# Shared expert A: all first products from rounded parts, the label arithmetic cut into pieces between them

## The chip, the cores and the metric

One Trainium2 chip, all 8 cores, one launch. Each core takes 8 of the 64 batch items (64 tokens of 256 values each, so 512 tokens) and all weights; the cores exchange nothing. The time is device microseconds of the slowest core.

## The reference, cut

```python
def _dense(x, wi_, wo_):
    return jax.nn.relu(x @ wi_) @ wo_
s0 = _dense(x, swi[0], swo[0])            # x: 64 x 64 x 256, swi: 256 x 1024, swo: 1024 x 256
s1 = _dense(x, swi[1], swo[1])
wi_sel, wo_sel = wi[type_label], wo[type_label]      # one of 5 experts per batch item
h = relu(einsum('bsd,bdf->bsf', x, wi_sel)); eo = einsum('bsf,bfd->bsd', h, wo_sel)
gate_in = concatenate([eo[:, 0], s0[:, 0], s1[:, 0]], -1)
w = softmax(relu(gate_in @ g1) @ g2, -1)
out = x + eo * w0 + s0 * w1 + s1 * w2
```

All of it is in float32.

## The kernel before, in words

Three dense layers run over each core's tokens: shared expert A (`swi[0]`, `swo[0]`), shared expert B, and the routed experts, for which the 8 batch items are sorted by label into six jobs (two of two items, four of one). `DC` = 2 halves of the contraction over 256, `FC` = 8 chunks of 128 of the 1024 hidden values.

Nearly all matmuls of A and B take three products in place of a plain float32 one. An operand `w` is cut into `w_hi` (ScalarE copies it to the type float32r: `upper`, line 568) and `w_lo` = `w` - `w_hi` (VectorE: `lower`, line 675), and hi x hi + lo x hi + hi x lo are summed in PSUM. `x_hi`, `x_lo` are the same for the input, `h_hi`, `h_lo` for the hidden values (`take`, line 537, on ScalarE; `low`, line 659, on VectorE). `PIECES` lists the column ranges of weights that are cut, in order; `w_hi_done` and `w_lo_done` count them. The list starts with the pieces of A's first weights, `A_WI`; the halves of A's second weights, `A_WO`, follow.

The first two of A's eight hidden chunks are the exception (`PLAIN` = 2): `x_raw` and `raw_A[0]` go into TensorE as they are, as soon as they have landed. To that end the columns of these chunks lie in front, by halves of the contraction, and are loaded in two pieces of 128 KB. TensorE then runs `hidden_A(f)` (x times a chunk of `swi[0]`, into one of four banks `hid`) and `project_A(f)` (that hidden chunk times `swo[0]`, into `out_bank`), then the routed units and B, in an order written out by hand. A chunk can overwrite a `hid` bank when its ReLU (`hid_taken`) and its low part (`h_lo_done`) have been taken (`hid_free`).

Each engine has its own program, written out in order; an engine waits on semaphores and nothing behind a waiting instruction passes it. The loads come from three queues: SyncE's (x half 0, weights 0, x half 1, weights 1, 2, 3, 4, then `swo[0]` in two halves), ScalarE's (`meta`: labels and a table of constants), GpSimd's (12 gathers of routed weights by expert number, 1 MB each). Seven of these gathers wait only for `rows_named`, the end of 15 small VectorE operations on the labels: `count_labels`, `choose_duos`, `choose_twins`, `name_rows`, each waiting for the one before (`chained`). `rank_batches` and `fill_places` finish the sorting later and release the copies into `xs_raw`, which the routed matmuls read; the first of these are `hidden_twins(TWINS1, ...)` (line 384), which also need the gathered first weights of jobs 2 and 3, gathers one and two.

One warm-up matmul on a tile of ones (`WARMUP`) runs ahead of everything.

Of the kernel before, what the change touches and what calls it, by code (L numbers as in the profile page):

```python
# [7 lines left out]
F32 = mybir.dt.float32  # L8
F32R = mybir.dt.float32r
I32 = mybir.dt.int32  # L10
ALU = mybir.AluOpType
# [3 lines left out]
P = 128  # L15
# [5 lines left out]
DC, FC = D // P, F // P  # L21
WCOL = DC * F
K3 = 1 + NSH
H = WCOL // 2
Q = H // 2
# [10 lines left out]

PLAIN = 2
LAG = 4
# [3 lines left out]
HIDS = 4  # L42
WARMUP = 1
FOUR = FC // 2
# [42 lines left out]

WIA_ENDS = (0, PLAIN * P, 2 * PLAIN * P, H, H + Q, WCOL)


def wiA_col(f, c):

    return (c * PLAIN + f) * P if f < PLAIN else (f * DC + c) * P


def build(nc):
# [14 lines left out]
    with ctx:  # L111
# [6 lines left out]
        def sem(name):  # L118
            return ctx.enter_context(nc.semaphore(name))
# [46 lines left out]
        x_loaded = [sem(f"x_loaded{c}") for c in range(DC)]  # L166
        wiA_loaded, woA_loaded = [sem(f"wiA_loaded{i}") for i in range(5)], [sem(f"woA_loaded{i}") for i in range(2)]
        wB_loaded = [sem("wiB_loaded"), sem("woB_loaded")]
# [20 lines left out]

        PIECES = [(raw_A[0], *home[0], a, b) for a, b in zip(WIA_ENDS[2:-1], WIA_ENDS[3:])]  # L190
        for src, to in ((raw_A[1], home[1]), (raw_job[0][1], home[0]), (raw_job[1][1], home[1]), (raw_B[0], home[2]), (raw_B[1], home[0])):
            PIECES += [(src, *to, 0, H), (src, *to, H, WCOL)]
        A_WI, (A_WO, DUO1_WO, DUO2_WO, B_WI, B_WO) = 0, range(3, len(PIECES), 2)

# [20 lines left out]
        def _(sp):  # L215
            def load_wiA(i):
                a, b = WIA_ENDS[i:i + 2]
                sp.dma_start(raw_A[0][:, a:b], block_of(swi_in[0], a, b)).then_inc(wiA_loaded[i], 16)  # L218
# [5 lines left out]
            load_wiA(3)  # L224
            load_wiA(4)
            for i in range(2):
# [26 lines left out]
        def _(pool):  # L253
# [22 lines left out]

            pool.wait_ge(hid_full, PLAIN)
            pool.wait_ge(w_lo_done, A_WI + 3)
            gather(1, 1)
# [19 lines left out]
        def _(pe):  # L299
# [15 lines left out]
            def hidden_A(f):  # L315
                pe.wait_ge(x_lo_done, DC)
                pe.wait_ge(w_lo_done, A_WI + f // 2)
                hidden_split(f, f * DC * P, *home[0], 0, TOK)
# [6 lines left out]
            def project_A(f):  # L325
                pe.wait_ge(w_lo_done, A_WO + 1 + f // FOUR)
                pe.wait_ge(h_lo_done, splits_to(f))
                for k in range(BLOCKS):
                    for i, (h, w) in enumerate(((h_hi, home[1][0]), (h_lo, home[1][0]), (h_hi, home[1][1]))):
                        mm = pe.matmul(A_to[k], h[:, f, k * P:(k + 1) * P], w[:, f * D:(f + 1) * D],  # L330
                                       start=(f == 0 and i == 0 and k % 2 == 0), stop=(f == FC - 1 and i == 2), skip_group_check=True)
                mm.then_inc(a_used, 1)
# [98 lines left out]
            for _ in range(WARMUP):  # L431
                pe.matmul(hid[HIDS - 1][:, :], ones[:, :], ones[:, 0:1].to_broadcast([P, 512]), start=True, stop=True)

            for c in range(DC):
                pe.wait_ge(x_loaded[c], 16)
                pe.wait_ge(wiA_loaded[c], 16)
                for f in range(PLAIN):
                    o = wiA_col(f, c)
                    mm = pe.matmul(hid[f][:, :], raw_A[0][:, o:o + P], x_raw[:, c, :], start=(c == 0), stop=(c == DC - 1),  # L439
                                   skip_group_check=True)  # L440
                    if c == DC - 1:
                        mm.then_inc(hid_full, 1)
            hidden_A(2)
            hidden_A(3)
            hidden_A(4)
            project_A(0)
            hidden_A(5)
            hidden_A(6)
# [87 lines left out]
        def _(act):  # L536
# [5 lines left out]
            def relu_A(f):  # L542
                take(f, h_hi[:, f, :], hid[f % HIDS][:, :])
# [24 lines left out]
            def upper(k):  # L568
                src, hi, _, a, b = PIECES[k]
                act.activation(hi[:, a:b], src[:, a:b], ACT.Copy).then_inc(w_hi_done, 1)  # L570
# [16 lines left out]
            act.activation(warm[:, :], ones[:, 0:1], ACT.Exp).then_inc(warmed, 1)  # L587
            for c in range(DC):
                act.wait_ge(x_loaded[c], 16)
                act.activation(x_hi[:, c], x_raw[:, c], ACT.Copy).then_inc(x_hi_done, 1)  # L590
            for i in range(3):
                act.wait_ge(wiA_loaded[2 + i], 16)
                upper(A_WI + i)
            relu_A(0)
            relu_A(1)
# [62 lines left out]
        def _(dve):  # L658
# [93 lines left out]
            def name_e_rows():  # L752
# [5 lines left out]
                dve.tensor_scalar(row_to[:, :], row_f[:, 1, :], table[:, T_TOKEN:T_TOKEN + 1], None, ALU.add).then_inc(e_rows_named, 1)  # L758

            count_labels()  # L760
            choose_duos()
            choose_twins()
            name_rows()
            for c in range(DC):
                dve.wait_ge(x_hi_done, c + 1)
                dve.tensor_tensor(x_lo[:, c], x_raw[:, c], x_hi[:, c].bitcast(F32), ALU.subtract).then_inc(x_lo_done, 1)
            for i in range(3):
                lower(A_WI + i)
            low_A(0)
# [111 lines left out]
```

## Time and profile before

| | |
|---|---|
| median of 3 runs | 101.13 us (92.19, 101.13, 102.02) |
| the profiled execution | 92.89 us |
| its span on the slowest core (core 3) | 90.8 us |
| spans of the 8 cores | 89.6 to 90.8 us |
| TensorE busy | 83.0 us (91%), 536 matmul records |
| VectorE, ScalarE, GpSimd busy | 39.9, 34.5, 20.0 us |
| moved by DMA | 20.40 MB |

The span runs from the first to the last instruction; 92.89 - 90.8 = 2.09 us lie outside it. A plain float32 matmul appears as two records in the trace (the one warm-up shows as x2, the four plain products as x8), one of the three rounded ones as one record. Rows are of core 3 unless another core is named.

### The profile page before, as it was taken

How to read it: one execution, taken by the hardware profiler on the slowest of the kernel's cores; microseconds unless marked ns; L12 is line 12 of the kernel's file. 1: busy time of each engine (PE TensorE's matmuls, PEld its weight loads, DVE VectorE, ACT ScalarE, POOL GpSimd, SP SyncE). 2: the span in 40 equal slices, each digit the busy share in tenths (PEclk: the TensorE clock that was granted, in tenths of full speed). 3: DMA queues.
4: the chain of work that ended last, by engine and by line, in shares of the span. 5: the costliest groups of instructions: out<-in, count | busy, mean ns of one | idle time of the engine just before them, and what ended most of it. 6: DMA issues, size and time to landing. Idle time of an engine off the chain costs nothing.

```text
span 90.8 us, 1378 instructions; the slowest of 8 cores (89.6 to 90.8 us)
## 1 busy us (share of the span) xinstructions
PE 83.0 (91%) x536; PEld 64.5 (71%) x536; DVE 39.9 (44%) x77; ACT 34.5 (38%) x57; POOL 20.0 (22%) x27
## 2 busy tenths in 40 slices
PE   5499991999999999999999999999999999999930
PEld 2134680989339999867999349866688899689930
DVE  0289645985700001830348305358444352108940
ACT  4423819425340404831283254977243420020000
POOL 1005887307674000004803200400400000000000
PEclk9999999999999999999999999999999999999998
DMA  1969999999999989999999949998012400000053
GB/s 45 285 142 310 312 349 334 332 343 350 357 318 354 318 332 365 332 321 339 332 347 318 338 179 188 283 323 311 9 58 78 153 0 0 7 0 0 0 166 65
DMA packets 5462, 20.40 MB, mean 225 GB/s; under 512 B 976, under 2 KB 2384, under 8 KB 3664
## 3 DMA queue, kind: packets, MB, share of 16 engines
q0 software_dynamic: 1920, 13.11, 42.0%
q1 hardware_dynamic: 3120, 6.89, 26.0%
q10 hardware_dynamic: 416, 0.32, 1.1%
q8 instruction: 4, 0.07, 0.3%
q14 instruction: 2, 0.02, 0.0%
HBM read 19.27 MB, written 1.05 MB: 224 GB/s over the span
## 4 chain that ended last, share of the span: by engine, by line
PE 78%; DMA 10%; SPq 3%; DVE 2%; ACT 1%; issue 1%
PE hid L311 17%; PE out_bank L330 13%; DMA raw<-swo_in 10%; PE hid L365 8%; PE job_bank L425 8%; PE hid L400 8%; PE out_bank L349 7%; PE job_bank L380 7%; PE job_bank L349 6%; SPq L218 2%; PE hid L412 2%; DVE home_lo L678 1%; ACT home_hi L570 1%; PE job_bank L496 1%; SPq L221 1%
## 5 line engine op out<-in xcount | busy, mean ns | idle before, releaser
L678 DVE TENSOR_TENSOR home_lo<-raw,home_hi 128x1024 fp32r<-128x1024 f32 (+1 forms) x13 | 14.1, 1100 | 9.2 <-ACT home_hi L570 9.1
L661 DVE SCALAR_TENSOR_TENSOR h_lo<-hid,h_hi 128x512 fp32r<-128x512 f32 x18 | 12.1, 688 | 11.2 <-ACT h_hi L540 11.2
L540 ACT ACTIVATE h_hi<-hid 128x512 fp32r<-128x512 f32 x18 | 10.4, 596 | 11.9 <-PE hid L311 9.2
L570 ACT ACTIVATE home_hi<-raw 128x1024 fp32r<-128x1024 f32 (+1 forms) x13 | 12.1, 956 | 3.7 <-DMA raw<-swo_in 2.0
L311 PE MATMUL hid<-x_hi,home_hi 128*128 128x512 f32 x28 | 11.7, 417 | 0.0
L330 PE MATMUL out_bank<-home_hi,h_hi 128*128 128x256 f32 x32 | 9.4, 294 | 1.8 <-DVE home_lo L678 1.8
L311 PE MATMUL hid<-x_lo,home_hi 128*128 128x512 f32 x28 | 11.0, 392 | 0.0
L311 PE MATMUL hid<-x_hi,home_lo 128*128 128x512 f32 x28 | 10.9, 390 | 0.0
L330 PE MATMUL out_bank<-home_hi,h_lo 128*128 128x256 f32 x32 | 9.0, 282 | 0.0
L330 PE MATMUL out_bank<-home_lo,h_hi 128*128 128x256 f32 x32 | 9.0, 282 | 0.0
L258 POOL DMA_INDIRECT raw<-wo_in,row_of x6 | 5.6, 941 | 14.9 <-PE job_bank L425 13.5
L661 DVE SCALAR_TENSOR_TENSOR duo_lo<-hid,duo_hi 128x512 fp32r<-128x512 f32 x2 | 1.4, 692 | 16.0 <-ACT duo_hi L540 16.0
L258 POOL DMA_INDIRECT raw<-wi_in,row_of x6 | 6.6, 1102 | 7.9 <-DVE row_of L729 6.5
L330 PEld LDWEIGHTS out_bank<-home_hi,h_hi 128*128 128x128 f32 x32 | 6.1, 190 | 3.1 <-DVE home_lo L678 2.2
L296 POOL DMA_INDIRECT e_rows<-unit_out,row_to x4 | 4.3, 1068 | 17.3 <-ACT unit_out L576 17.0
L365 PE MATMUL hid<-xs_raw,raw 128*128 128x128 f32 x64 | 7.7, 276 | 0.0
L365 PEld LDWEIGHTS hid<-xs_raw,raw 128*128 128x128 f32 x64 | 7.4, 192 | 0.4 <-issue 0.4
L425 PE MATMUL job_bank<-raw,h_plain 128*64 128x256 f32 x64 | 7.3, 382 | 0.0
L400 PE MATMUL hid<-raw,xs_raw 128*64 128x512 f32 x32 | 7.3, 598 | 0.0
L439 PE MATMUL hid<-x_raw,raw 128*128 128x512 f32 x8 | 5.7, 875 | 1.2 <-DMA raw<-swi_in 1.2
L311 PEld LDWEIGHTS hid<-x_hi,home_hi 128*128 128x128 f32 x28 | 5.3, 189 | 1.4 <-issue 0.6
L425 PEld LDWEIGHTS job_bank<-raw,h_plain 128*64 128x64 f32 x64 | 4.4, 137 | 2.5 <-issue 0.4
(103 smaller groups left out, 137.4 us busy)
## 6 DMA issues: line engine op xcount, KB each, us to landing
raw<-swo_in SPq DMA_DIRECT2D x2, 512.0 KB, 9.8
raw<-swi_in SPq DMA_DIRECT2D x1, 1024.0 KB, 9.6
raw<-swo_in SPq DMA_DIRECT2D x1, 1024.0 KB, 7.6
raw<-swi_in SPq DMA_DIRECT2D x3, 256.0 KB, 5.9
g_sb<-g_in SPq DMA_DIRECT2D x1, 768.0 KB, 9.0
x_raw<-x_in SPq DMA_DIRECT2D x2, 256.0 KB, 3.8
xs_raw<-xt_in SPq DMA_DIRECT2D x1, 512.0 KB, 11.3
e_out<-e_rows SPq DMA_DIRECT2D x1, 512.0 KB, 4.3
```

Of the source, the lines that this page charges most:

```text
L258: pool.indirect_dma_start(raw_job[j][i][:, :], None, w, bass.IndirectOffsetOnAxis(row_of[:, j:j + 1], 0)).then_inc(gathered[j][i], 16)
L311: mm = pe.matmul(hid[q % HIDS][:, 0:n], w[:, o:o + P], x[:, c, x0:x0 + n], start=(c == 0 and i == 0), stop=(c == DC - 1 and i == 2))
L330: mm = pe.matmul(A_to[k], h[:, f, k * P:(k + 1) * P], w[:, f * D:(f + 1) * D], start=(f == 0 and i == 0 and k % 2 == 0), stop=(f == FC - 1 ...
L349: mm = pe.matmul(B_to[k], h[:, f, k * P:(k + 1) * P], w[:, f * D:(f + 1) * D], start=(f == 0 and i == 0), stop=(f == FC - 1 and i == 2))
L365: mm = pe.matmul(hid[q % HIDS][:, g * PT:(g + 1) * PT], raw_job[j][0][:, o:o + P], xs_raw[:, c, x0:x0 + PT], start=(g == 0 and c == 0), st ...
L380: mm = pe.matmul(unit_bank(u)[:, 0:D], h[:, f, 0:PT], w[:, f * D:(f + 1) * D], start=(f == 0 and i == 0), stop=(f == FC - 1 and i == 2))
L400: mm = pe.matmul(to[i * S:(i + 1) * S], xs_raw[:, c, x0:x0 + S], w[:, half, c], start=(c == 0), stop=(c == DC - 1), skip_group_check=True)
L425: mm = pe.matmul(unit_bank(u)[i * S:(i + 1) * S, 0:D], h_plain[:, f, i * S:(i + 1) * S], raw_job[j][1][:, f * D:(f + 1) * D], start=(f == ...
L540: act.activation(to, frm, how).then_inc(hid_taken, 1)
L570: act.activation(hi[:, a:b], src[:, a:b], ACT.Copy).then_inc(w_hi_done, 1)
L661: dve.scalar_tensor_tensor(out=to, in0=frm, scalar=0.0, in1=upper_part.bitcast(F32), op0=ALU.max, op1=ALU.subtract).then_inc(h_lo_done, 1)
L678: dve.tensor_tensor(lo[:, a:b], src[:, a:b], hi[:, a:b].bitcast(F32), ALU.subtract).then_inc(w_lo_done, 1)
```

## The change

- `PLAIN` goes. A's chunks 0 and 1 are summed from the three rounded products as the others are, first all of contraction half 0 for both chunks, then half 1: 12 matmuls in place of 4 plain ones. They wait for `x_lo_done` and for the first `w_lo_done`.
- A's first weights are loaded in four pieces of 256 KB (two chunks each) in place of 128, 128, 256, 256, 256 KB, and all four are cut into hi and lo (before: the last three).
- `WARMUP` goes from 1 to 3.
- `hidden_A(5)` moves ahead of `project_A(0)`.
- ScalarE: x half 0, weights 0, x half 1, weights 1, 2, 3. VectorE: the low parts of x half 0 and weights 0 come first; the label arithmetic follows in three parts with the low part of x half 1 and of weights 1 between them.

```diff
-PLAIN = 2
-WARMUP = 1
+WARMUP = 3
-WIA_ENDS = (0, PLAIN * P, 2 * PLAIN * P, H, H + Q, WCOL)
+WIA_ENDS = (0, Q, H, H + Q, WCOL)
...
-        PIECES = [(raw_A[0], *home[0], a, b) for a, b in zip(WIA_ENDS[2:-1], WIA_ENDS[3:])]
+        PIECES = [(raw_A[0], *home[0], a, b) for a, b in zip(WIA_ENDS[:-1], WIA_ENDS[1:])]
-        A_WI, (A_WO, DUO1_WO, DUO2_WO, B_WI, B_WO) = 0, range(3, len(PIECES), 2)
+        A_WI, (A_WO, DUO1_WO, DUO2_WO, B_WI, B_WO) = 0, range(4, len(PIECES), 2)
...
-            load_wiA(4)
...
-            pool.wait_ge(hid_full, PLAIN)
-            pool.wait_ge(w_lo_done, A_WI + 3)
+            pool.wait_ge(w_lo_done, A_WI + 4)
             gather(1, 1)
...
-                pe.wait_ge(w_lo_done, A_WI + f // 2)
+                pe.wait_ge(w_lo_done, A_WI + 1 + f // 2)
...
+            pe.wait_ge(w_lo_done, A_WI + 1)
             for c in range(DC):
-                pe.wait_ge(x_loaded[c], 16)
-                pe.wait_ge(wiA_loaded[c], 16)
-                for f in range(PLAIN):
-                    o = wiA_col(f, c)
-                    mm = pe.matmul(hid[f][:, :], raw_A[0][:, o:o + P], x_raw[:, c, :], start=(c == 0), stop=(c == DC - 1),
-                                   skip_group_check=True)
+                pe.wait_ge(x_lo_done, c + 1)
+                for f in range(2):
+                    o = (f * DC + c) * P
+                    for i, (w, x) in enumerate(((home[0][0], x_hi), (home[0][0], x_lo), (home[0][1], x_hi))):
+                        mm = pe.matmul(hid[f][:, :], w[:, o:o + P], x[:, c, :], start=(c == 0 and i == 0), stop=(c == DC - 1 and i == 2),
+                                       skip_group_check=True)
...
             hidden_A(4)
+            hidden_A(5)
             project_A(0)
-            hidden_A(5)
...
+            upper_x(0)
+            upper_wi(0)
+            upper_x(1)
+            for i in range(1, 4):
+                upper_wi(i)
...
+            lower_x(0)
+            lower(A_WI)
             count_labels()
+            lower_x(1)
             choose_duos()
+            lower(A_WI + 1)
             choose_twins()
             name_rows()
-            for c in range(DC):
-                ...
-            for i in range(3):
-                lower(A_WI + i)
+            lower(A_WI + 2)
+            lower(A_WI + 3)
             low_A(0)
             low_A(1)
             lower(A_WO)
```

VectorE's program from the label arithmetic to the low part of the first half of `swo[0]`, before. `keys`, `left`, `rows`, `top`, `row_of` are steps of the label arithmetic, `row_of` (L729) the last of them, for which GpSimd's gathers wait:

```order
L703 TENSOR_SCALAR lab<-meta 128x8 [waits meta_loaded]
...
L729 TENSOR_SCALAR row_of<-job_lab,meta 128x6 [waits place_step]
L766 TENSOR_TENSOR x_lo<-x_raw,x_hi 128x512 [waits x_hi_done] x2
L678 TENSOR_TENSOR home_lo<-raw,home_hi 128x512 [waits w_hi_done] x3
L661 SCALAR_TENSOR_TENSOR h_lo<-hid,h_hi 128x512 [waits hid_taken] x2
L678 TENSOR_TENSOR home_lo<-raw,home_hi 128x1024 [waits w_hi_done]
```

And of the change:

```order
L763 TENSOR_TENSOR x_lo<-x_raw,x_hi 128x512 [waits x_hi_done]
L679 TENSOR_TENSOR home_lo<-raw,home_hi 128x512 [waits w_hi_done]
L704 TENSOR_SCALAR lab<-meta 128x8 [waits meta_loaded]
...
L763 TENSOR_TENSOR x_lo<-x_raw,x_hi 128x512 [waits x_hi_done,place_step]
L715 TENSOR_SCALAR keys<-keys 128x5
...
L679 TENSOR_TENSOR home_lo<-raw,home_hi 128x512 [waits w_hi_done,place_step]
L690 TENSOR_TENSOR rows<-left,meta 128x20
...
L730 TENSOR_SCALAR row_of<-job_lab,meta 128x6 [waits place_step]
L679 TENSOR_TENSOR home_lo<-raw,home_hi 128x512 [waits w_hi_done] x2
L662 SCALAR_TENSOR_TENSOR h_lo<-hid,h_hi 128x512 [waits hid_taken] x2
L679 TENSOR_TENSOR home_lo<-raw,home_hi 128x1024 [waits w_hi_done]
```

The 15 label operations stood ahead of everything; now four low parts stand ahead of `row_of`, and there are six low parts of x and A's first weights in all where there were five.

TensorE's program at the same place, before: the warm-up, the four plain products, chunk 2 (L311), chunk 4, the first projection (L330), and chunk 5 behind it:

```order
L432 MATMUL hid<-ones 128x512 [waits ones_done]
L439 MATMUL hid<-x_raw,raw 128x512 [waits wiA_loaded0,x_loaded0]
...
L439 MATMUL hid<-x_raw,raw 128x512 [waits wiA_loaded1,x_loaded1]
...
L311 MATMUL hid<-x_hi,home_hi 128x512 [waits w_lo_done,x_lo_done]
...
L311 MATMUL hid<-x_hi,home_hi 128x512 [waits hid_taken,h_lo_done,w_lo_done,x_lo_done]
...
L330 MATMUL out_bank<-home_hi,h_hi 128x256 [waits h_lo_done,w_lo_done]
...
L311 MATMUL hid<-x_hi,home_hi 128x512 [waits hid_taken,h_lo_done,w_lo_done,x_lo_done]
```

And of the change, with chunks 0 and 1 at L433 and chunks 4 and 5 both ahead of the projection (L322):

```order
L424 MATMUL hid<-ones 128x512 [waits ones_done]
L424 MATMUL hid<-ones 128x512 x2
L433 MATMUL hid<-x_hi,home_hi 128x512 [waits x_lo_done,w_lo_done]
...
L433 MATMUL hid<-x_hi,home_hi 128x512 [waits x_lo_done]
...
L303 MATMUL hid<-x_hi,home_hi 128x512 [waits w_lo_done,x_lo_done]
...
L303 MATMUL hid<-x_hi,home_hi 128x512 [waits hid_taken,h_lo_done,w_lo_done,x_lo_done]
...
L303 MATMUL hid<-x_hi,home_hi 128x512 [waits hid_taken,h_lo_done,w_lo_done,x_lo_done]
...
L322 MATMUL out_bank<-home_hi,h_hi 128x256 [waits h_lo_done,w_lo_done]
```

The waits for loads have become waits for low parts, and the second wait for `hid_taken` (chunk 5) now stands ahead of the projection.

## Rows read from the trace of the kernel before

**Rows 1.** Chain that ended last, in order of time, core 3: start, length, what.
```profile
4.00 9.47 DMA raw<-swo_in
...
14.59 1.24 DVE home_lo L678
15.87 1.69 PE out_bank L330 x12
17.56 2.75 PE hid L311 x12
...
23.12 3.58 PE hid L400 x16
...
81.26 5.86 PE job_bank L349 x48
```

**Rows 2.** Timeline of core 3, TensorE's matmuls: start, length, what, idle before.
```profile
1.00 2.07 PE L432 MATMUL hid<-ones 128*128 128x512 f32 x2 [1.00 <-POOL ones L254]
4.27 5.68 PE L439 MATMUL hid<-x_raw,raw 128*128 128x512 f32 x8 [1.20 <-DMA raw<-swi_in]
```

**Rows 3.** Waits of TensorE, core 3: total us, times, longest us.
```profile
PE out_bank L330 <- DVE home_lo L678: 1.8, 1, 1.8
```

**Rows 4.** Chain in order of time of core 1, whose first projection starts earliest.
```profile
14.92 1.69 PE out_bank L330 x12
```

**Rows 5.** Timeline of core 7, TensorE's weight loads: start, length, what, idle before.
```profile
4.83 0.50 PEld L439 LDWEIGHTS hid<-x_raw,raw 128*128 128x128 f32 x2 [3.33 <-DMA x_raw<-x_in]
...
10.12 0.34 PEld L439 LDWEIGHTS hid<-x_raw,raw 128*128 128x128 f32 x1 [0.52 <-issue]
10.97 0.23 PEld L311 LDWEIGHTS hid<-x_hi,home_hi 128*128 128x128 f32 x1 [0.52 <-issue]
```

**Rows 6.** The same of core 3.
```profile
8.50 0.19 PEld L439 LDWEIGHTS hid<-x_raw,raw 128*128 128x128 f32 x1 [0.35 <-issue]
8.93 0.19 PEld L439 LDWEIGHTS hid<-x_raw,raw 128*128 128x128 f32 x1 [0.24 <-issue]
```

**Rows 7.** Timeline of core 3, ScalarE.
```profile
6.27 0.63 ACT L590 ACTIVATE x_hi<-x_raw 128x512 fp32r<-128x512 f32 x1 [1.91 <-DMA x_raw<-x_in]
7.74 0.63 ACT L570 ACTIVATE home_hi<-raw 128x512 fp32r<-128x512 f32 x1 [0.84 <-DMA raw<-swi_in]
21.47 0.82 ACT L607 ACTIVATE xs_raw<-x_raw 128x128 f32 x2 [1.89 <-issue]
```

**Rows 8.** Timeline of core 3, VectorE and GpSimd.
```profile
3.94 0.17 DVE L703 TENSOR_SCALAR lab<-meta 128x8 f32<-128x8 int32 x1 [3.94 <-DMA meta<-meta_in]
...
6.93 0.23 DVE L729 TENSOR_SCALAR row_of<-job_lab,meta 128x6 int32<-128x6 f32 x1
7.07 1.29 DVE L766 TENSOR_TENSOR x_lo<-x_raw,x_hi 128x512 fp32r<-128x512 f32 x2
7.45 1.29 POOL L258 DMA_INDIRECT raw<-wi_in,row_of  x1 [6.50 <-DVE row_of L729]
8.40 0.69 DVE L678 TENSOR_TENSOR home_lo<-raw,home_hi 128x512 fp32r<-128x512 f32 x1
15.73 1.88 DVE L661 SCALAR_TENSOR_TENSOR h_lo<-hid,h_hi 128x512 fp32r<-128x512 f32 x3
19.86 0.17 DVE L750 CAST batch_of<-batch_f 128x8 int32<-128x8 f32 x1
```

**Rows 9.** Windows of core 3: length, busy us per engine, granted clock, DMA share, GB/s.
```profile
15.87:30.00 14.13, 14.13 (x86) 10.58 (x87) 7.49 (x21) 4.80 (x9) 6.61 (x10) 1.00 0.99 339
```

**Rows 10.** Timeline of core 1, ScalarE.
```profile
7.56 0.63 ACT L590 ACTIVATE x_hi<-x_raw 128x512 fp32r<-128x512 f32 x1 [3.02 <-DMA x_raw<-x_in]
8.52 0.63 ACT L570 ACTIVATE home_hi<-raw 128x512 fp32r<-128x512 f32 x1 [0.33 <-DMA raw<-swi_in]
```

**Rows 11.** DMA issues in the window 8.9 to 9.3, core 3: the second gather, us to landing.
```profile
raw<-wi_in,row_of POOLq DMA_INDIRECT x1, 12.6
```

More of the change, by code:

```diff
@@ L84, in constants @@
     return t
-WIA_ENDS = (0, PLAIN * P, 2 * PLAIN * P, H, H + Q, WCOL)
-def wiA_col(f, c):
-    return (c * PLAIN + f) * P if f < PLAIN else (f * DC + c) * P
+WIA_ENDS = (0, Q, H, H + Q, WCOL)
 def build(nc):
@@ L166, in build @@
         x_loaded = [sem(f"x_loaded{c}") for c in range(DC)]
-        wiA_loaded, woA_loaded = [sem(f"wiA_loaded{i}") for i in range(5)], [sem(f"woA_loaded{i}") for i in range(2)]
+        wiA_loaded, woA_loaded = [sem(f"wiA_loaded{i}") for i in range(4)], [sem(f"woA_loaded{i}") for i in range(2)]
         wB_loaded = [sem("wiB_loaded"), sem("woB_loaded")]
@@ L587, in _, with upper_x, upper_wi @@
             act.activation(warm[:, :], ones[:, 0:1], ACT.Exp).then_inc(warmed, 1)
-            for c in range(DC):
+            def upper_x(c):
                 act.wait_ge(x_loaded[c], 16)
                 act.activation(x_hi[:, c], x_raw[:, c], ACT.Copy).then_inc(x_hi_done, 1)
-            for i in range(3):
-                act.wait_ge(wiA_loaded[2 + i], 16)
+            def upper_wi(i):
+                act.wait_ge(wiA_loaded[i], 16)
                 upper(A_WI + i)
+            upper_x(0)
[3 more added lines that the diff above has]
+                upper_wi(i)
             relu_A(0)
@@ L758, in name_e_rows, with lower_x @@
                 dve.tensor_scalar(row_to[:, :], row_f[:, 1, :], table[:, T_TOKEN:T_TOKEN + 1], None, ALU.add).then_inc(e_rows_named, 1)
+            def lower_x(c):
+                dve.wait_ge(x_hi_done, c + 1)
+                dve.tensor_tensor(x_lo[:, c], x_raw[:, c], x_hi[:, c].bitcast(F32), ALU.subtract).then_inc(x_lo_done, 1)
+            lower_x(0)
+            lower(A_WI)
             count_labels()
+            lower_x(1)
             choose_duos()
+            lower(A_WI + 1)
             choose_twins()
             name_rows()
[L764 to L767, printed above, removed]
-                lower(A_WI + i)
+            lower(A_WI + 2)
+            lower(A_WI + 3)
             low_A(0)
@@ L854 @@
     swi = laid_in(L0_cond_swi)
-    n = WIA_ENDS[2]
-    early = swi[0, :, 0:n].reshape(P, PLAIN, DC, P).transpose(0, 2, 1, 3).reshape(P, n)
-    swi = np.stack([np.concatenate([early, swi[0, :, n:]], axis=1), swi[1]])
     same = {
```

## The prediction

> **What bounds the kernel now.** I read the chain of waits in order of time first. From the first projection on [rows 1], at 15.87 us on core 3, every piece of it is TensorE work to 87.12 us (81.26 + 5.86): 71.25 us in which TensorE waits for nobody. Ahead of it stand the load of `swo[0]`, its high and its low part. So the change, which touches only what lies ahead of the projection, is worth the shift of one moment, the start of `project_A(0)`, unless something later becomes a wait. Then the timeline of the first 16 us: a warm-up from 1.00 to 3.07, 1.20 us idle, the plain products from 4.27 [rows 2], chunks 2 to 4, and 1.8 us of waiting [rows 3]. The projection of core 1 starts at 14.92 [rows 4], those of the others between the two. Core 3 is the slowest of the eight because it starts there last.
>
> The moment must be compared at equal work. The change puts `hidden_A(5)` ahead of the projection: six rounded products, 2.75 / 12 = 0.23 us each [rows 1], 1.37 us. So the mark to beat is 15.87 + 1.37 = 17.24 on core 3 and 14.92 + 1.37 = 16.29 on core 1.
>
> **The clock at the start.** The granted clock of the windows view is 1.00 everywhere here, so the level is read from spacing. A plain record's weights are loaded 0.85 us after the last one's on core 7 (10.12 to 10.97 [rows 5]) and 0.43 on core 3 (8.50 to 8.93 [rows 6]): 1.2 GHz and 2.4. Core 3 has risen by 8.50, some 4 us after steady work began at 4.27; core 7 rises only about 11.0, some 6.2 us after its own start at 4.83. With three warm-ups steady work starts at 1.00 and lasts 6 records x 0.86 = 5.1 us, to 6.1. By the same 4 to 6.2 us the rise falls between 5.0 and 7.2. I take all real products at 2.4 GHz. The Trainium skill, TensorE: Matmul & The Clock Gate, Part 1, says that the half rate is the default and that sustained activity releases it; core 3's and core 7's rows agree.
>
> **Work removed and added on TensorE.** Out go 8 plain records: 5.7 us as they ran on core 3, 8 x 0.43 = 3.4 at full clock. In come 12 rounded products, 12 x 0.23 = 2.7 us. If nothing waited, chunks 0 to 5 would be 36 x 0.228 = 8.2 us of work. But their inputs now pass ScalarE and VectorE.
>
> **The new chain, core 3.** Durations: a high part 0.63 [rows 7], a low part of x 0.65 (1.29 for two), of 512 weight columns 0.69, of a hidden chunk 0.63 [rows 8]; about 0.04 for each handover.
> - Weights 0 are now 256 KB. They can't land before the 128 KB of today (4.27 [rows 2]) plus the further 128 KB, 0.4 us at 339 GB/s [rows 9], nor should they land after x half 1, which is behind them in both queues (6.27 [rows 7]). Bounds 4.6 and 6.3; I take the middle, 5.4. High and low part: 5.4 + 0.67 + 0.73 = 6.8. First product 6.8; the warm-ups ended at 6.1 and cost nothing.
> - VectorE then counts labels. The 15 label operations take 3.94 to 7.16 [rows 8], 0.215 us each; six of them are 1.29 us, to 8.1. Only then comes the low part of x half 1 (its high part, landing 6.3 to 7.7, is there by then), to 8.75. TensorE finished half 0 at 8.2 and waits 0.5. Half 1 runs from 8.75 to 10.1.
> - `choose_duos`, four operations, 0.86 us, to 9.6; low part of weights 1 to 10.3 (landing 7.74 as today, since 1024 KB stand ahead of it and with it in both orders [rows 7]). Chunk 2 starts at 10.3, waits 0.2.
> - `choose_twins` and `name_rows`, five operations, 1.07 us; two low parts of weights, 1.4; `low_A(0)`, 0.65. Chunk 4 overwrites the bank of chunk 0 and so starts at 10.3 + 3.15 = 13.45, where TensorE was ready at 10.3 + 2.73 = 13.0. Chunks 4 and 5: 2.73, so the projection starts at **16.2**. The low part of `swo[0]` (1.24 [rows 1]) ends 0.65 + 1.24 after `low_A(0)`, at 15.4, if the half has landed by 13: not last any more.
>
> That is 1.0 us better than the mark of 17.24. In short the projection starts at 5.9 us after the low part of weights 1: 3.15 on VectorE and 2.73 on TensorE.
>
> **The new chain, core 1.** x half 1 lands at 7.56 today and weights up to 1024 KB at 8.52 [rows 10]. Weights 0 lie between 4.9 and 7.5, middle 6.2; low part 7.6; labels 8.9; x low 9.5; `choose_duos` 10.4; weights 1 low 11.1; plus 5.9: **17.0**, 0.7 later than its mark of 16.29. The cores with early loads gain up to 1 us, those with late ones lose as much. What counts is the slowest of the eight, and the cores' loads differ by chance: 17.24 before, about 17.0 after. **Sum: -0.2 us.**
>
> **What hides the rest.** The first gathers are issued after `row_of`: 7.45 today, 10.3 + 1.07 + 0.3 = 11.7 in the change, 4.2 us later; six gathers, each with its issue, queue behind it on GpSimd. The reader of the first two is `hidden_twins` at 23.12 [rows 1]. The second gather lands at 9.01 + 12.6 = 21.6 today [rows 11]: a cover of 1.5 us. In the change it is wanted at 16.2 + (23.12 - 15.87 - 1.37) = 22.1. If DMA never stood idle the delay would cost nothing, as the same bytes are moved in another order. An estimate: behind weights 1 (7.74 [rows 7]) SyncE still has 1.57 MB, 4.6 us at 339 GB/s [rows 9], to 12.3; the first gather has been issued at 11.7 + 1.29 = 13.0 [rows 8]. So DMA idles 0.7 us, the second gather lands at 22.3, and the wait is 0.2. I take 0.1. `xs_raw` has no cover either: `batch_of` 19.86 and the copy from 21.47 to 22.3 [rows 7, 8], 0.8 ahead of its reader; in the change both ends move with VectorE's chain and meet at about 22.3. That may add 0 to 0.4; I leave it within the same 0.1. All later gathers have over 2 us.
>
> A rule to weigh: DMA: Bandwidth & Descriptors, Issuing engines are not separate DMA queues, in the Trainium skill, says that transfers of all issuing engines run on the same 16 DMA engines and interleave. By it `swo[0]`, 9.47 us under way today [rows 1], lands sooner when the gathers start later. Without the rule, the row kept as it is, its low part would end at 14.59 + 1.24 = 15.8, still ahead of the 16.2, so the sum is the same either way; by the rule there is room to spare on a core that gets there early.
>
> **The number.** The span goes from 90.8 to 90.8 - 0.2 + 0.1 = 90.7; with the 2.09 us outside it that is 92.8. The mean of the cores gains 0.2 as well, and I round down: **92.7 us**. The profile's 92.89 is 0.7 above the lowest of the three runs shown and 8.2 below their median.
>
> **Rivals.**
> 1. *The loads come at their lower bounds.* Weights 0 at 4.6, x half 1 at 6.7: VectorE's chain then runs 0.8 us sooner and the late cores lose nothing: projection at 15.4 on the slowest, 1.8 before the mark, 91.0. For it: no wait in the chain is then for a load. Against: the loads of all eight cores would have to hurry. 0.14.
> 2. *The gathers land late by as much as they are issued late* (the other side). Landing 21.6 + 4.2 = 25.8 against 22.1: 3.7 us of waiting, 96.4; it decides from a landing over 24.0 on. Against: 12.6 us from issue to landing is mostly queueing behind bytes that will be gone. 0.08.
> 3. *The clock rises late on a core.* If warm-ups don't count and a core's clock rises only 6.2 us after its first product at 6.8, as on core 7 [rows 5], those 6.2 us run at half speed and lose 3.1, less the 1.1 of waits above that they fill: +2.0, 94.7. Against: 5.1 us of warm-ups are longer than the 4 us after which core 3 had risen. The same page's rule that activity releases the clock speaks against it too. 0.08.
> 4. *VectorE's chain alone is longer*, loads at their upper bounds: weights 0 at 6.3 on core 3, 7.5 on core 1: projection at 18.3, +1.1, 93.9. 0.15.
>
> **Chances.** The likeliest, -1.0 to +0.9 around 92.7, has 0.55. 2%, 1.9 us, is about what a measurement of this kernel can tell from no change. Rival 1 sits at that bound and counts as faster; rival 2 and half of rival 3 count as slower. Faster by over 2% 0.14, within 2% 0.73, slower 0.13 (0.12 and a remainder). For an execution like the profiled one the range is 91.0 to 94.7, the ends of rivals 1 and 3; rival 2 is left outside. The three runs shown of this kernel lie at 92.19 and at 101.13 and 102.02, a gap of 9 us which no row here explains and no part of the change touches; a median may fall on either side of it. So the range on record, 91.0 to 102.0, reaches to the upper of them.
>
> **What would show it.** Right: products of chunk 0 from 6.5 to 7.8 with 0.23 spacing; TensorE's waits ahead of the projection for VectorE's low parts, 1 us in all; projection at 16 to 17.2; first gather issued near 12; no or a short wait at the twins. Wrong: a projection before 15.4 or after 18; weights spaced 0.43 after 7.5; a wait of over 1 us at `hidden_twins` for a gather.

## The result and the profile after

| | before | after |
|---|---|---|
| time, us | 92.19 and 92.47 in the comparison | 93.69 median of 4 (93.27 to 93.94) |
| profiled execution, us | 92.89 | 93.61 |
| span of its slowest core, us | 90.8 (core 3) | 91.4 (core 0) |
| start of the last stage of TensorE's chain (the x48 row), us | 80.3 to 81.3 | 80.0 to 82.8 |
| DMA time lost in 10 to 16 us, by core, us | 0.1 to 0.4 | 1.5 to 3.2 |

The change took 1.0142 times as long as the kernel before (95% interval 1.0072 to 1.0213), about 1.3 us. Executions of 101 us and more, of any kernel here, stand in no comparison: wherever the clock of such a one is on record, two or more of its cores had a granted clock of about 0.83. "Last stage" is the x48 row of `job_bank` at the end of TensorE's chain. "DMA time lost" is the sum over the windows 10:12, 12:14 and 14:16 of 2 us x (1 - GB/s / 339), with 339 GB/s as the full rate [rows 9]. Each trace is one execution, and that of the kernel before took 92.89 us, 0.7 above its medians in e1 to e8 (92.13 and 92.18 on two chips): differences of some tenths between two traces can be of the execution and not of the kernel.

**The front: better than predicted on most cores.** First the page of the changed kernel (engines in 40 slices of 2.3 us, core 0), then the chain in order of time of its core 3:

```profile
PEclk9997599999999999999999999999999999999999
...
GB/s 22 244 143 307 361 127 57 298 290 251 305 316 319 308 373 369 330 341 326 355 351 348 315 330 414 281 270 350 296 61 36 197 0 7 0 0 0 0 29 201
```
```profile
15.73 1.43 PE out_bank L322 x12
...
21.37 3.58 PE hid L392 x16
...
57.34 1.40 PE hid L303 x6
58.73 1.02 issue
59.75 3.67 PE job_bank L417 x32
...
80.59 5.86 PE job_bank L341 x48
```

The projection starts at 15.73 against the mark of 17.24, and the twins at 21.37 against 23.12 [rows 1]: 1.75 us sooner on this core. On seven cores the twins start 0.1 to 1.8 us sooner, 0.9 on average; on core 0 they start 1.1 later. That is a mean of 0.7 us over the eight, about what the trace of the kernel before is above its medians, so how much of it the change brought is open. But on core 3 the last stage starts at 80.59 against 81.26, only 0.67 sooner: behind the twins this core lost 1.1 us, of which 1.02 stand in one row, ahead of the projection of the second twins. From the first matmul of the twins to that last stage (timelines of all cores) the kernel before takes 58.2 us on every core; the change takes 58.5 to 61.1, on average 1.3 us more.

**The DMA hole.** Windows of core 4, columns as in [rows 9], before and then after:

```profile
12.00:14.00 2.00, 2.00 (x10) 1.63 (x10) 1.70 (x2) 1.40 (x2) 1.70 (x2) 1.00 1.06 336
14.00:16.00 2.00, 2.00 (x14) 1.77 (x13) 1.40 (x3) 1.17 (x3) 1.70 (x2) 1.00 0.93 332
```
```profile
12.00:14.00 2.00, 2.00 (x11) 1.53 (x10) 2.00 (x4) 1.75 (x3) 1.58 (x2) 1.00 0.26 88
14.00:16.00 2.00, 2.00 (x11) 1.68 (x10) 2.00 (x4) 1.65 (x3) 1.51 (x2) 1.00 0.94 238
```

336 GB/s became 88. The chain of core 4, after, shows the order of events:

```profile
10.80 0.24 DVE row_of L730
11.04 0.28 issue
11.32 1.30 POOL raw L251
12.62 0.30 issue
12.92 9.83 DMA raw<-wi_in,row_of
22.75 0.04 issue
22.80 3.65 PE hid L392 x14
```

The first gather's instruction runs from 11.32 to 12.62. The DMA row at 12.92 is already the second gather, counted from the start of its own instruction. In slices of 0.2 us the core moves nothing from 13.4 to 14.0 and 164 GB/s only from 14.2 on. The first gather's bytes begin to move 1.6 us after its instruction ended; by core this took 0.7 us on five and 1.5 to 1.9 on cores 0, 2 and 4. The second gather lands at 22.75, and the twins' weight load shows the wait (timeline of core 4, TensorE's weight loads):

```profile
22.80 0.20 PEld L392 LDWEIGHTS hid<-raw,xs_raw 128*64 128x64 f32 x4 [1.08 <-DMA raw<-wi_in,row_of]
...
33.80 1.86 PEld L357 LDWEIGHTS hid<-xs_raw,raw 128*128 128x128 f32 x16 [0.76 <-issue]
...
51.44 0.29 PEld L392 LDWEIGHTS hid<-raw,xs_raw 128*64 128x64 f32 x4 [0.56 <-DMA raw<-wi_in,row_of]
```

Three of its routed stages start late, at 22.8, 33.8 and 51.4 us. For the one at 33.8 the timeline names only "issue", but what it reads, the fifth gather, landed at 33.74 (at 30.69 in the kernel before). In the kernel before cores 3 and 4 have nothing over 0.4 us there but two gaps of 0.81 at a change of banks, which the change has too.

**A second way to be late.** ScalarE of core 3, before and then after, at its copy of a routed result into `unit_out`; behind the latter its DMA issue (us to landing):

```profile
56.88 0.38 ACT L576 ACTIVATE unit_out<-job_bank 128x256 f32<-128x256 f32 x1 [1.50 <-PE job_bank L380]
57.16 1.05 ACT L570 ACTIVATE home_hi<-raw 128x1024 fp32r<-128x1024 f32 x1
```
```profile
57.84 0.38 ACT L570 ACTIVATE unit_out<-job_bank 128x256 f32<-128x256 f32 x1 [4.01 <-DMA e_rows<-unit_out,row_to]
58.12 1.05 ACT L564 ACTIVATE home_hi<-raw 128x1024 fp32r<-128x1024 f32 x1
59.06 0.59 ACT L534 ACTIVATE h_plain<-hid 128x512 f32<-128x512 f32 x1
```
```profile
e_rows<-unit_out,row_to POOLq DMA_INDIRECT x1, 15.0
```

The scatter of an earlier result must have left `unit_out` before the next is copied into it. Before, it took 10.4 to 11.6 us from issue to landing on the eight cores and the copy waited for TensorE on every one; after, it took 13.2 to 15.0 and the copy waits for it on every one. Behind the copy in ScalarE's queue stands `h_plain`, which the second twins' projection reads: the 1.02 us above.

**Core 0.** TensorE's timeline, and its window 8 to 10, after:

```profile
1.00 4.64 PE L424 MATMUL hid<-ones 128*128 128x512 f32 x6 [1.00 <-POOL ones L247]
7.94 0.69 PE L433 MATMUL hid<-x_hi,home_hi 128*128 128x512 f32 x1 [2.29 <-DVE home_lo L679]
8.43 0.63 PE L433 MATMUL hid<-x_lo,home_hi 128*128 128x512 f32 x1
8.85 0.63 PE L433 MATMUL hid<-x_hi,home_lo 128*128 128x512 f32 x1
```
```profile
8.00:10.00 2.00, 2.00 (x5) 1.61 (x6) 1.80 (x8) 1.22 (x3) 0.00 (x0) 0.52 1.02 333
```

Weights 0 came late here (6.50 us; 4.46 to 5.65 on the other cores). TensorE stood idle for 2.29 us after its warm-ups, the granted clock read 0.52, the level of 1.2 GHz, and products ran 0.43 apart until 11.4. The other seven cores idled at most 1.4 us and ran 0.23 apart, three of them after one or two slower products. This fall is not what makes the change slower: in its three other executions, of 93.27 to 93.94 us, no core had a mean granted clock under 0.99 (core 0 here: 0.981), and core 4, whose products ran at the full clock from the second on, reaches its last stage at 82.6 against 82.8 here. The chain of core 0 further on:

```profile
25.48 19.35 DMA raw<-wo_in,row_of
44.85 11.29 DMA raw<-swi_in
56.16 1.07 ACT home_hi L564
57.25 1.24 DVE home_lo L679
58.49 0.04 issue
58.53 1.66 PE hid L303 x6
```

SyncE loads B's first weights only when the gather of job 1's second weights has landed (`gathered[1][1]`): here at 44.85 us. In the kernel before that load is issued at 38.2 to 40.3 by core (40.33 on core 3, with 9.6 us to landing).

### The profile page after: what moved, and what is told of

Read it like the earlier page. It is cut to its first block, busy times and chain, and to the rows that moved or that the text cites. A ratio compares the mean times of both kernels' runs of the same rounds, so it can differ in the third digit from the quotient of the medians.

```text
span 91.4 us, 1395 instructions; the slowest of 8 cores (88.5 to 91.4 us)
## 1 busy us (share of the span) xinstructions
PE 85.2 (93%) x544; PEld 67.8 (74%) x544; DVE 40.4 (44%) x78; ACT 35.5 (39%) x58; POOL 19.9 (22%) x27
## 4 chain that ended last, share of the span: by engine, by line
PE 42%; DMA 39%; DVE 6%; POOLq 3%; ACT 3%; issue 2%; POOL 2%; SPq 0%
DMA raw<-wo_in,row_of 21%; DMA raw<-swi_in 18%; PE hid L303 17%; PE out_bank L341 7%; PE job_bank L341 6%; PE hid L433 5%; PE job_bank L417 4%; POOLq L203 2%; DVE home_lo L679 2%; ACT home_hi L564 2%; POOL xs_raw L267 1%; PE job_bank L490 1%; DVE h_lo L662 1%; ACT h_hi L534 1%; PE hid L507 1%
## 5 line engine op out<-in xcount | busy, mean ns | idle before, releaser
L679 DVE TENSOR_TENSOR home_lo<-raw,home_hi 128x1024 fp32r<-128x1024 f32 (+1 forms) x14 | 14.6, 1068 | 10.4 <-ACT home_hi L564 10.4
L662 DVE SCALAR_TENSOR_TENSOR h_lo<-hid,h_hi 128x512 fp32r<-128x512 f32 x18 | 12.2, 688 | 10.2 <-ACT h_hi L534 10.2
L564 ACT ACTIVATE home_hi<-raw 128x1024 fp32r<-128x1024 f32 (+1 forms) x14 | 12.7, 931 | 4.4 <-DMA raw<-swi_in 3.1
L303 PE MATMUL hid<-x_hi,home_lo 128*128 128x512 f32 x28 | 10.9, 391 | 0.0
L251 POOL DMA_INDIRECT raw<-wo_in,row_of x6 | 5.9, 984 | 15.6 <-PE job_bank L417 14.2
L322 PE MATMUL out_bank<-home_hi,h_hi 128*128 128x256 f32 x32 | 9.3, 291 | 0.0
L322 PE MATMUL out_bank<-home_lo,h_hi 128*128 128x256 f32 x32 | 9.0, 283 | 0.0
L322 PE MATMUL out_bank<-home_hi,h_lo 128*128 128x256 f32 x32 | 9.0, 283 | 0.0
L251 POOL DMA_INDIRECT raw<-wi_in,row_of x6 | 6.0, 999 | 13.3 <-DVE row_of L730 11.6
L288 POOL DMA_INDIRECT e_rows<-unit_out,row_to x4 | 4.6, 1156 | 17.6 <-ACT unit_out L570 17.3
L392 PE MATMUL hid<-raw,xs_raw 128*64 128x512 f32 x32 | 8.0, 598 | 0.0
L322 PEld LDWEIGHTS out_bank<-home_hi,h_hi 128*128 128x128 f32 x32 | 6.1, 191 | 0.9 <-issue 0.8
L322 PEld LDWEIGHTS out_bank<-home_hi,h_lo 128*128 128x128 f32 x32 | 6.1, 191 | 0.1
## 6 DMA issues: line engine op xcount, KB each, us to landing
xs_raw<-xt_in SPq DMA_DIRECT2D x1, 512.0 KB, 10.2
```

The lines of the kernel that those rows point to most:

```text
L251: pool.indirect_dma_start(raw_job[j][i][:, :], None, w, bass.IndirectOffsetOnAxis(row_of[:, j:j + 1], 0)).then_inc(gathered[j][i], 16)
L288: pool.indirect_dma_start(e_rows, to, unit_out[u % 2][:, :], None).then_inc(e_written[u], 16)
L303: mm = pe.matmul(hid[q % HIDS][:, 0:n], w[:, o:o + P], x[:, c, x0:x0 + n], start=(c == 0 and i == 0), stop=(c == DC - 1 and i == 2))
L392: mm = pe.matmul(to[i * S:(i + 1) * S], xs_raw[:, c, x0:x0 + S], w[:, half, c], start=(c == 0), stop=(c == DC - 1), skip_group_check=True)
L662: dve.scalar_tensor_tensor(out=to, in0=frm, scalar=0.0, in1=upper_part.bitcast(F32), op0=ALU.max, op1=ALU.subtract).then_inc(h_lo_done, 1)
L679: dve.tensor_tensor(lo[:, a:b], src[:, a:b], hi[:, a:b].bitcast(F32), ALU.subtract).then_inc(w_lo_done, 1)
```

## The experiments

My theory after reading the two traces: the rounded start itself is worth a little, and the time is lost because the gathers are released about 3.7 us later, behind four low parts in VectorE's queue. Rivals: the rounded start costs time by itself; the warm-ups or the clock do; what costs is the idle DMA and not the lateness of the gathers; chunk 5 in front does it. Times are medians, ratios stand against the kernel before on the same chip with 95% intervals. "Last stage" is its start over the eight cores (80.3 to 81.3 before, 80.0 to 82.8 in the change), and "projection" the first matmul of `project_A(0)` in the timelines (14.9 to 15.9, and 15.5 to 17.8).

**e1: the change, with the whole label chain ahead of every low part on VectorE.**

```diff
-            lower_x(0)
-            lower(A_WI)
...
-            lower_x(1)
...
-            lower(A_WI + 1)
...
+            lower_x(0)
+            lower(A_WI)
+            lower_x(1)
+            lower(A_WI + 1)
```

> The changed kernel with the 15 label operations back ahead of everything on VectorE (then x low 0, weights 0 low, x low 1, weights 1, 2, 3 low); everything else as in the change. Theory (the loss is the late first gather): the first gather is issued near 7.5 to 8.6 us as before, no stretch without DMA traffic behind 12 us, TensorE's stretch behind the first projection returns to 69.9 us on all cores; the first products start near 8.6 in place of 5.9 to 7.9, the first projection near 16.5 to 17, the time 92.3 to 92.8 us. Rival (the loss is the rounding of chunks 0 and 1 and VectorE's queue in general): the first projection moves to 17.5 or later and the time stays at 93.5 or rises.

Measured: 95.02 us, 1.0335 (1.0286 to 1.0385). Gathers issued at 7.45 to 8.9 as before, at most 1.0 us of DMA time lost, 58.2 us from the twins to the last stage on every core. But the first product came at 8.4 to 9.8, and around it, between 8.2 and 10.5, the granted clock fell on every core (core 7's timeline, core 1's window):

```profile
1.00 5.02 PE L424 MATMUL hid<-ones 128*128 128x512 f32 x6 [1.00 <-POOL ones L247]
9.49 0.80 PE L433 MATMUL hid<-x_hi,home_hi 128*128 128x512 f32 x1 [3.47 <-DVE home_lo L679]
```
```profile
10.00:12.00 2.00, 2.00 (x6) 1.52 (x6) 1.98 (x4) 0.64 (x2) 1.50 (x2) 0.50 1.02 311
```

The loss behind the twins is gone, a larger one stands in front of them: projection at 18.3 to 20.7, last stage 82.2 to 84.6. Two effects were mixed (late products, half clock); e5 parts them.

**e2: the kernel before, with the gathers held back, and nothing else** (in the run 4.8 us on average, where the change holds them back 3.7).

```diff
             pool.wait_ge(rows_named, 1)
+            pool.wait_ge(w_lo_done, A_WI + 3)
```

> The kernel before with one wait added on GpSimd: the first gather also waits for the low part of the last piece of A's first weights (about 11.3 to 12.5 us in place of 7.5 to 8.6). Nothing else changes. Theory (late gathers alone cost what the change lost): DMA falls idle for 2 to 3 us near 12 to 15, TensorE waits some 1 to 2 us in all behind the first projection, time 1 to 2% over before. Rival (the gathers have cover enough, the loss lies elsewhere): within 0.5% of before, or faster, since the first half of swo lands sooner.

Measured: 94.31 us, 1.0249 (1.0214 to 1.0285), slower by itself. First gather at 12.3 to 13.2, 2.5 to 3.9 us of DMA time lost, on average 1.9 us more from the twins to the last stage; on core 6 there is a wait at the twins of the same kind (window, then TensorE's weight loads):

```profile
12.00:14.00 2.00, 2.00 (x10) 1.48 (x8) 1.37 (x3) 1.52 (x3) 1.12 (x1) 1.00 0.09 27
```
```profile
23.33 0.20 PEld L401 LDWEIGHTS hid<-raw,xs_raw 128*64 128x64 f32 x4 [0.99 <-DMA raw<-wi_in,row_of]
```

And ScalarE waits for `e_rows` on all eight cores. No rounding, clock or warm-up is changed here, so the lateness alone is enough for a loss of this kind.

**e3: the kernel before, with three warm-ups** (`WARMUP = 3`).

> The kernel before with three warm-up matmuls in place of one. Theory (before runs its plain products at half clock and a wait for swo takes back part of what a faster start gives): weights of plain records 0.43 us apart from the first or second on, chunk 2 starts 0.3 to 1 us sooner where its weights are there, first projection 0.3 to 0.8 us sooner on most cores but bound by swo at 14.9 to 15.9, time 0 to 0.7% under before. Rival (the clock costs nothing because loads set the start): same within 0.2%.

Measured: 102.03 us (101.75 to 102.30 in seven executions), which stands in no comparison. In its trace two cores have a granted clock of 0.83; the six at full clock have spans of 89.1 to 90.1 us, where the kernel before has 89.6 to 90.8. Inconclusive; e8 asks the same with two.

**e4: the change, with one warm-up** (`WARMUP = 1`).

> The changed kernel with one warm-up in place of three. Theory (warm-ups bring the clock up ahead of the first products): the 12 first products and more take 0.43 us each until the clock rises some 4 to 6 us after they begin, the first projection comes 1.5 to 3 us later, time 94.5 to 96. Rival (VectorE's low parts set the pace and hide the half clock): within 0.5% of the changed kernel, 93.7.

Measured: 93.52 us (93.14 to 94.11), 1.0164 (1.0122 to 1.0205): the time of the change. My expectation missed. Its products ran 0.43 apart until 10.0 to 12.1 and the projection came at 16.4 to 17.6, on average 0.7 us later than in the change, yet the last stage started at 80.5 to 82.8, on average only 0.2 later. What the two warm-ups buy at the projection is mostly lost again behind the twins, where this run loses 0.8 us on average and the change 1.3.

**e5: e1 with seven warm-ups**, so that the clock can't fall.

> The changed kernel with the label operations ahead of everything on VectorE, as in the experiment before it, and seven warm-ups in place of three. There TensorE stood idle from 6.0 to 8.4 or 9.8 us, the clock had fallen to half when its products came (granted clock 0.50), and the first projection came at 18.0 to 20.4. Theory (the clock was the whole of that loss, the late gathers the whole of the change's): 14 warm-up records reach to about 8.7 us, the 36 first products run 0.23 us apart from 8.7 to 9.8 on, the first projection starts at 16.9 to 18.0, nothing waits behind it, time 92.0 to 93.0. Rival (the products of chunks 0 and 1 in rounded form cost more than the plain ones even so): projection at 18 or later on most cores and time 94 or more.

Measured: 93.60 us, 1.0138 (1.0108 to 1.0168). Full clock, gathers at 7.4 to 8.4, at most 0.5 us of DMA time lost, 58.2 us behind the twins on every core, and ScalarE's copy waits for TensorE again. The chain of core 3:

```profile
1.00 8.44 PE hid L424 x14
9.44 2.75 PE hid L433 x12
12.19 5.44 PE hid L303 x24
17.63 1.43 PE out_bank L322 x12
```

The six chunks run without a gap, 8.2 us, but from 9.44. The projection starts at 17.3 to 18.2 and all that is behind it is late by that: last stage 81.2 to 82.1. So the rounded start costs time with early gathers too, at most these 1.4%: the seven warm-ups run right up to the first product here, and on cores 0, 2 and 7 they held it back by up to 1 us. Against e1, the falling clock cost about 2% by the two ratios, 1.8 us (1.4 by the medians, which are of two chips).

**e6: e2 with half the delay** (`w_lo_done, A_WI + 1`).

> The kernel before with the first gather held only until the low part of the first rounded weights (9.4 to 10.6 us in place of 7.5 to 8.6), half the delay of the earlier experiment, which cost 2.5%. Theory (what costs is the stretch in which DMA has nothing to move: SyncE's loads end near 12 us and a gather's first bytes move some 2.7 us after its issue): no idle DMA, or under 1 us, and time within 0.5% of before. Rival (a gather lands late by as much as it is issued late, whatever DMA does meanwhile): half the cost, +1.0 to +1.4%.

Measured: 93.50 us, 1.0114 (1.0079 to 1.0148). The wait held longer than I had assumed, to 10.2 to 11.1; DMA time lost 0.3 to 2.6 us; on average 0.8 us more from the twins to the last stage. My theory gave no more than 0.5%, for gathers at 9.4 to 10.6; a delay as short as that was not tried. A first gather 2.9 us later costs 1.1%, one 4.8 us later 2.5%.

**e7: the kernel before, with chunk 5 ahead of the projection.**

```diff
-            project_A(0)
             hidden_A(5)
+            project_A(0)
```

> The kernel before with the sixth hidden chunk ahead of the first projection, one part of the change alone. Theory (it fills the wait for the low part of swo, which only the late cores have: up to 1.8 us on one of the eight): projection at or under 17.24 with the chunk done, the slowest core 0.2 to 1 us sooner, time 0 to 0.8% under before, unless a bank that is not yet free takes it back. Rival (the slowest core is set elsewhere): same within 0.2%.

Measured: 91.94 us, 0.9966 (0.9942 to 0.9989): a small gain over the kernel before, 0.3 us, and faster than the change. The likely reason, not tested by itself: the chunk gives TensorE work where the wait of [rows 3] stood.

**e8: the kernel before, with two warm-ups.**

> The kernel before with two warm-ups in place of one: four records from 1.0 to about 4.4 us, so that the plain products at 4.3 to 5.4 follow with little or no idle time. Theory (the clock rises 4 to 6 us after steady work began): plain records 0.43 us apart from 5 to 7.5 us on in place of 8.2 to 11, chunk 2 from 0 to 1 us sooner, time 0 to 0.7% under before. Rival (loads and low parts set the start of chunk 2 in any case, and a start of chunk 2 that is sooner waits for swo): same within 0.3%.

Measured: 92.21 us, 0.9998 (0.9973 to 1.0023). Plain products ran 0.43 apart from 5 to 7 us on (core 1: from 10), but chunk 2 still started only at 9.8 to 10.9 (9.4 to 11.0 before), on seven cores after a wait for its low part.

**e9: e5, with the first low part of x on GpSimd**, to take it off VectorE.

```diff
+            pool.wait_ge(x_hi_done, 1)
+            pool.tensor_tensor(x_lo[:, 0], x_raw[:, 0], x_hi[:, 0].bitcast(F32), ALU.subtract).then_inc(x_lo_done, 1)
```

> The changed kernel with the labels ahead of everything on VectorE, seven warm-ups, and the low part of x half 0 taken on GpSimd ahead of its gathers, so that VectorE has 0.65 us less ahead of the first product. Theory (with the gathers early, VectorE's queue ahead of the first product is what the rounding of chunks 0 and 1 costs): first product 0.3 to 0.65 us sooner than the 9.2 to 10 us there, if the warm-ups leave room, projection at 16.5 to 17.5, time 93.0 to 93.4, against 93.6. Rival (the warm-ups or the loads hold the first product): 93.6 again.

Measured: 93.77 us, 1.0201 (1.0162 to 1.0239): not better. GpSimd's row and VectorE's beside it, core 3:

```profile
4.47 1.26 POOL L255 TENSOR_TENSOR x_lo<-x_raw,x_hi 128x512 fp32r<-128x512 f32 x1 [3.53 <-ACT x_hi L586]
```
```profile
4.57 1.22 DVE L692 TENSOR_TENSOR onehot<-meta,lab 128x40 f32<-128x40 f32 x1
```

The operation on `onehot` takes 0.20 in e5. Started while GpSimd ran, it ended with it. What VectorE gained it lost there, and the seven warm-ups held the start to 9.2 to 9.6 anyway, so on an earlier first product this run decides nothing.

**e10: e7 with two warm-ups.**

> The kernel before with the two parts of the change that delay nothing: the sixth hidden chunk ahead of the first projection (alone 0.34% under before) and a second warm-up (alone no difference). Theory (the earlier clock gains only where the wait for swo no longer takes it back): 0.3 to 0.8% under before, 91.5 to 91.9 us. Rival: no more than the first of them alone, -0.3%.

Measured: 91.59 and 91.64 us, two executions only, 0.9965 (0.9936 to 0.9994): no more than e7.

**e11: the change, with the gate's weights (771 KB) loaded right behind `swo[0]`**, so that DMA has work in the hole.

```diff
+            sp.dma_start(g1_sb[:, :, :], g1_in.rearrange("p (j n) -> p j n", n=D)).then_inc(g_loaded, 16)
+            sp.dma_start(g2_sb[:, :, :], g2_in.rearrange("p (m k) -> p m k", k=K3)).then_inc(g_loaded, 16)
             sp.dma_start(eye[:, :], eye_in).then_inc(eye_loaded, 16)
```

> The changed kernel with the loads of the gate's weights (771 KB, 2.3 us of DMA) moved from the end of SyncE's queue to right behind swo, so that the idle stretch of DMA from 12 to 15 us is filled with bytes that must be moved anyway. First gather issued at 11 to 12.5 us as in the change. Theory (the routed weights are what TensorE waits for, and they are late because they are issued late): the idle stretch goes and the time stays at 93.3 to 94.0, or rises where the gate's bytes delay the first gathers. Rival (idle DMA as such is the loss, whatever bytes fill it): the time falls to 92.5 or less.

Measured: 93.99 us, 1.0241 (1.0169 to 1.0313). In 12 to 14 us the eight cores move 285 to 347 GB/s; core 0, where the change moved 51 GB/s:

```profile
12.00:14.00 2.00, 2.00 (x10) 1.53 (x9) 2.00 (x4) 1.99 (x3) 1.48 (x2) 1.00 1.00 336
```

It gained nothing: 59.7 to 62.1 us from the twins to the last stage, on average 2.3 us more than before. A hole filled with what is wanted at 80 us doesn't bring the gathers forward.

**e12: the change, with chunk 5 back behind the projection.**

> The changed kernel with the sixth hidden chunk behind the first projection again, one part of the change undone. Theory (in the change the low half of swo is no longer last, and the gathers set the time): within 0.4% of the change, 93.4 to 94.0, and where a core waits 0.5 us for a bank ahead of chunk 4, nothing moves. Rival (the move helps or hurts here by itself): 0.5% or more away from it.

Measured: 93.57 us, 1.0181 (1.0102 to 1.0261), the time of the change. The projection starts at 14.1 to 15.1, with the chunk still to come, but the last stage at 79.5 to 82.3, about as in the change, and ScalarE waits 1.65 to 3.73 us for `e_rows`. The order at the projection is not what costs.

## Why the prediction was wrong

The forecast was 92.7 us, 0.2 under the execution profiled before; measured is 93.69 and a loss of 1.4%. The time lies within 91.0 to 94.7, but it moved the other way than forecast; that it lies within is owed to the width of the range and not to the mechanism.

- **The clock at the start: right on seven cores.** Their real products ran 0.23 apart, on cores 1, 4 and 5 after one or two that took 0.4 to 0.7. By the spacing the rise came between 4 and 7.1 us, where 5.0 to 7.2 was forecast. Core 0 fell back, as above.
- **The new chain, core 3: right to 0.9 us at its start and 0.5 at its end, on the early side.** First product 5.89 (6.8 predicted), second half 8.40 (8.75), chunk 2 at 9.95 (10.3), first gather 11.10 (11.7), projection 15.73 (16.2). Weights 0 landed at 4.46, ahead of the middle that I took (5.4) and even of my lower bound of 4.6. The order of VectorE's queue, and that `swo[0]` no longer ends last, were as stated.
- **The new chain, core 1, and the term "-0.2": the slowest core was missed.** Core 1 had 17.0 predicted and 16.46 measured. I had the late cores lose what the early ones gain; six gained 0.5 to 1.8 us at the twins, core 1 0.1, and only core 0 lost. But the term stood for the slowest of the eight, and that is core 0: its projection came at 17.8 against the mark of 17.24, +0.6 in place of -0.2. The mean of the eight, 0.7 sooner, does not set the time.
- **"What hides the rest": the step that failed.** The term "+0.1" for it was 1.3 us on average of the cores and 2.9 on core 4. "DMA idles 0.7 us" was 1.5 to 3.2 us. The two ends in the sum were about right (core 3: 12.3 predicted and 12.73 measured for the last of `swo[0]`, 13.0 and 12.39 for the end of the first gather's instruction), but its bytes start only 0.7 us after that end on five cores and 1.5 to 1.9 on the other three, and while the last few loads run out the rate falls well before zero. The Trainium skill, DMA: Bandwidth & Descriptors, Specifications, gives about 1 us to the first byte of a transfer issued by GpSimd; the 0.7 to 1.9 us here lie around it. An estimate with that figure of the Trainium skill would have put the idle time at 1.7.
- **"All later gathers have over 2 us": the same step's larger miss.** I followed the first two gathers and then their readers. But DMA is the second full resource: from 16 to 45 us its share is 0.97 or more on every core in both kernels. In 45 to 56 us the kernel before has some slack on cores 3, 4 and 6 (0.84 to 0.89) and the change on none (0.99 to 1.03). So a hole at 13 us is made up for nowhere before that: on core 4 the fifth gather lands at 33.74 (30.69 before), job 1's second weights at 42.34 (40.32) and B's first weights at 53.91 (51.02). What is wanted before that pays: the twins, the duos, B's weights (through SyncE's wait for `gathered[1][1]`), and the scatter whose landing frees `unit_out`. That scatter I had in no step. Each wait is 0.3 to 1.1 us, on each core others, and on core 4 the whole loss is 2.9.
- **The rivals.** Rival 2 had the place right (a wait of TensorE for the gather at the twins, 1.08 us on core 4; "over 1 us" there was one of my signs of being wrong) and the mechanism half right: the landing was 22.75 on core 4, not 25.8, as bytes ahead of it were gone, and 96.4 was too much. Rival 3 came on one core, but the other way round: the clock did not rise late, it had risen and fell again in 2.29 us of waiting. With the late weights 0 it set that core's projection at 17.8. Rival 1 (projection at 15.4) nearly came true on four cores, at 15.5 to 15.8, but not on the slowest, for which it was meant, and on core 4 the waits took it back. Rival 4 (loads at their upper bounds) came on core 0 alone, where weights 0 landed at 6.50: an estimate by my chain of core 1 puts its projection at 17.3, and the rest is the clock.
- **Which of the two costs decides.** e2 and e6 show that late gathers alone cost 1.1 to 2.5%; e5, that with them early the rounded start costs up to 1.4%; e1, what the clock adds. And in every trace whose first gather starts by 9.3 us (the kernel before, e1, e5, e7 to e10) each core takes 58.2 us from the twins to the last stage, whatever its front; in every one where it starts after 10.2 (the change, e2, e4, e6, e11, e12) the mean is 0.8 to 2.3 us longer. Both costs come out of one place: 3.2 us of label operations and 0.7 us for each low part stand in one queue, and either the gathers or the first products come second. Before, the plain products needed nothing from VectorE, and the labels ran beside them.

The size fits too. Behind the twins e6 loses 0.8 us on average (gathers 2.9 us late) and e2 1.9 (4.8 us late); an estimate on the line between them gives 1.2 for the change's 3.7, and its trace has 1.3. In time that line gives 1.7%, 1.5 us, where 1.4% was measured. The small difference is within what two traces can show. Left open are how much of the 0.7 us at the front the change really gains, why the first bytes take 0.7 us on some cores and 1.5 to 1.9 on others, and why e3 took 102 us each time.

## What to carry to other kernels

Where transfers run full from start to end, the time at which a long row of them is released is as hard a limit as the first matmul: find who releases them, and count every instruction put in front of it, plus the time to the first byte. Cover must be read for the whole row up to the first slack of DMA, buffers that a landing frees included, and not for the first reader. A faster matmul form that needs another engine's result wasn't faster at the start here, where that engine has the critical row of small operations; and of a bundle of edits, try each alone: here the one that was free (chunk 5 ahead of the projection, 0.9966) was hidden under the others.

## What the hardware showed that I had not expected

- The granted clock fell in or just behind a short idle time: with 2.29 us (core 0 of the change) and 3.47 us (core 7 of e1) of waiting behind 4.6 to 5 us of warm-ups products were back at 0.43 us, with a granted clock of 0.50 to 0.52; with 0.9 to 1.4 us on other cores they were not. In these runs warm-ups helped only where the work followed on closely.
- A small VectorE operation (128x40, two inputs in SBUF) took 1.22 us in place of 0.20 beside a GpSimd operation on two SBUF tensors, and ended 0.06 us after it. The Trainium skill, SBUF — State Buffer, SBUF: two separate sides, says that GpSimd and VectorE share a pair of ports as an exclusive lock, which an operation holds to its end; these two rows agree.
